# Strassen's algorithm for both projections of a mixture of low-rank experts, as a pipeline two pairs ahead

### Which function is being tuned?

```python
def _L0_ffn_ref(x, A, B, Wr):
    ...
    xf = x.reshape(-1, x.shape[-1])
    scores = xf @ Wr.T
    top_vals, top_idx = jax.lax.top_k(scores, TOPK)
    gates = jax.nn.softmax(top_vals, axis=-1)
    G = jnp.zeros((N, K), xf.dtype).at[jnp.arange(N)[:, None], top_idx].set(gates)
    h = jnp.einsum('nd,krd->nkr', xf, A)
    out = jnp.einsum('nkr,kdr->nd', h * G[:, :, None], B)
    return (out * SCALING).reshape(*prefix, -1)
...
x = x + _L0_ffn_ref(_layernorm(x, axis=-1), L0_ffn_A, L0_ffn_B, L0_ffn_Wr)
```

### Which lines change?

One level of Strassen's algorithm in Winograd's form takes the place of both products: the two batches of a pair are the two rows of blocks, the halves of the channels the two columns. Seven products of 128 x 512 by 512 x 512 (four matmuls each) replace eight. The sums of the weights' blocks are made once at the start, those of `wa` on VectorE and those of `wb` on GpSimd; the sums of x's and h's blocks for each pair on GpSimd; the combinations of the products on VectorE, with the first product copied out by ScalarE. The residual moves from VectorE to GpSimd. The router scores stay plain products. TensorE's order becomes a pipeline: up(j), with the transposes and scores of pair j+2 between two of its products, then the transposes of h of pair j+1, then down(j+2). The sums for the next stage are made in place in `blocks`, two early and two late in a step, and the blocks of a pair are loaded only after the sums of the pair before are stored.

```diff
+MX11, MX12, MX22, MX21, MXS1, MXS2, MXS4 = range(7)
+MXS3 = MX21
+MB11, MB21, MB22, MB12, MT1, MT2, MT4 = range(7)
+MT3 = MB12
+M_PRODUCTS = [(MX11, MB11), (MX12, MB21), (MXS2, MT2), (MXS3, MT3), (MXS1, MT1), (MX22, MT4), (MXS4, MB22)]
+M_SUMS_NEEDED = {2: 2, 3: 3, 5: 4, 6: 4}
+M_TU2, M_T11, M_TU3, M_T22, M_TV, M_T21, M_T12 = range(1, 8)
+M_TAKES = 7
+M_PARTS = [(0, 0, MX11), (1, 1, MX22), (1, 0, MX21), (0, 1, MX12)]
+DOWN_BANKS = [7, 4, 5, 6, 7, 4, 5]
+UP_BANKS = [4, 5, 6, 7, 4, 5, 6]
+M_TAKEN_AT = [None, M_T11, M_TU2, M_TU3, M_TV, M_T21, M_T12]
...
+def each_step_two_ahead(engine, body):
+
+    body(0, 2)
+    with engine.Fori(1, PAIRS - 2) as j:
+        body(j, 2)
+    body(PAIRS - 2, 1)
+    body(PAIRS - 1, 0)
...
-        sums = sb("sums", [P, 4, HALF_K])
...
                 norm.load(sp, 0)
-
-                load_columns(sp, wa, w_a, columns(ER + EXPERTS)[::-1], wa_loaded[::-1])
-                load_columns(sp, wb, w_b, columns(D), wb_loaded)
-
-                def body(it, more):
-                    if more:
-                        norm.load(sp, it + 1)
-                    if not is_first(it):
-                        sp.wait_ge(sums_made, it)
+                sp.dma_start(ident[:, :], eye).then_inc(ident_loaded, 16)
+                sp.dma_start(wr[:, :, :], w_a.rearrange("(c p) n -> p c n", p=P)[:, :, ER:ER + EXPERTS]).then_inc(wr_loaded, 16)
+                load_blocks(wa, w_a, wa_loaded)
+                norm.load(sp, 1)
+                load_blocks(wb, w_b, wb_loaded)
+
+                def body(j, left):
+                    if left == 2:
+                        norm.load(sp, j + 2)
+                    if not is_first(j):
+                        sp.wait_ge(sums_stored, 64 * j)
                     for n in range(2):
                         sp.dma_start(blocks[:, n, :, :],
-                                     rows(w_gu, it, n).rearrange("p (k n) -> p k n", k=2)).then_inc(blocks_full, 16)
+                                     rows(w_gu, j, n).rearrange("p (k n) -> p k n", k=2)).then_inc(blocks_full, 16)
                     for p in range(2):
-                        sp.wait_ge(x_tile[p].free, x_tile[p].turn(it))
-                        sp.dma_start(xr[:, p, :], rows(x_in, it, p)).then_inc(x_tile[p].full, 16)
-                    for p in range(2):
-                        sp.wait_ge(y_ready[p], it + 1)
-                        sp.dma_start(rows(x_out, it, p), xr[:, p, :]).then_inc(x_tile[p].free, 16)
-                    sp.wait_ge(sums_made, it + 1)
-                    sp.dma_start(w_sums[bass.ds(it * (4 * P), 4 * P), :].rearrange("(t p) n -> p t n", p=P),
-                                 sums[:, :, :]).then_inc(sums_stored, 16)
-
-                each_step_from_one(sp, body)
-                sp.wait_ge(sums_stored, 16 * PAIRS)
+                        sp.wait_ge(x_tile[p].free, x_tile[p].turn(j))
+                        sp.dma_start(xr[:, p, :], rows(x_in, j, p)).then_inc(x_tile[p].full, 16)
+                    for p in (1, 0):
+                        sp.wait_ge(y_ready[p], 2 * (j + 1))
+                        sp.dma_start(rows(x_out, j, p), xr[:, p, :]).then_inc(x_tile[p].free, 16)
+
+
+                    for t, (n, k) in enumerate(((0, 0), (1, 1), (1, 0), (0, 1))):
+                        sp.wait_ge(sums_made, 4 * j + (1, 3, 2, 4)[t])
+                        sp.dma_start(w_sums[bass.ds(j * (4 * P) + t * P, P), :], blocks[:, n, k, :]).then_inc(sums_stored, 16)
+
+                each_step_two_ahead(sp, body)
...
+                def sums_of(a, ready):
+
+                    nc.gpsimd.tensor_tensor(a[:, MXS1, :, :], a[:, MX21, :, :], a[:, MX22, :, :], ALU.add).then_inc(ready, 1)
+                    pool.drain()
+                    nc.gpsimd.tensor_tensor(a[:, MXS2, :, :], a[:, MXS1, :, :], a[:, MX11, :, :], ALU.subtract).then_inc(ready, 1)
+                    nc.gpsimd.tensor_tensor(a[:, MXS3, :, :], a[:, MX11, :, :], a[:, MX21, :, :], ALU.subtract).then_inc(ready, 1)
+                    pool.drain()
+                    nc.gpsimd.tensor_tensor(a[:, MXS4, :, :], a[:, MX12, :, :], a[:, MXS2, :, :], ALU.subtract).then_inc(ready, 1)
+
+                def x_sums(j):
+                    pool.wait_ge(xT_ready, 4 * (j + 1))
+                    pool.wait_ge(scores_full, 2 * (j + 1))
+                    sums_of(xT, xs_ready)
+
+                def h_sums(j):
+                    pool.wait_ge(hT_ready, 4 * (j + 1))
+                    sums_of(hT, hs_ready)
+
+                def residual(j):
+                    for n, (p, i, part) in enumerate(((0, 0, u1), (1, 1, t22), (1, 0, u3), (0, 1, u2))):
+                        if n < 2:
+                            pool.wait_ge(x_tile[p].full, x_tile[p].turn(j))
+                        pool.wait_ge(up_taken, M_TAKES * j + (M_T11, M_T22, M_T21, M_T12)[n])
+                        out = xr[:, p, i * BANK:(i + 1) * BANK]
+                        nc.gpsimd.tensor_tensor(out, out, part[:, :], ALU.add).then_inc(added, 1)
+                        pool.drain().then_inc(y_ready[p], 1)
+
+                def block_sums(j, first):
+
+                    b11, b21 = blocks[:, 0, 0, :], blocks[:, 0, 1, :]
+                    b12, b22 = blocks[:, 1, 0, :], blocks[:, 1, 1, :]
+                    if first:
+                        pool.wait_ge(blocks_full, 32 * (j + 1))
+                        nc.gpsimd.tensor_tensor(b11, b12, b11, ALU.subtract).then_inc(sums_made, 1)
+                        pool.drain()
+                        nc.gpsimd.tensor_tensor(b12, b22, b12, ALU.subtract).then_inc(sums_made, 1)
+                        pool.drain()
+                    else:
+                        nc.gpsimd.tensor_tensor(b22, b22, b11, ALU.subtract).then_inc(sums_made, 1)
+                        pool.drain()
+                        nc.gpsimd.tensor_tensor(b21, b21, b22, ALU.subtract).then_inc(sums_made, 1)
+                        pool.drain()
+
                 pool.memset(norm.nhalf[:, :], -0.5).then_inc(made, 1)
                 pool.wait_ge(made, 1)
                 norm.pool(pool, 0)
-
-                def body(it, more):
-                    b11, b21 = blocks[:, 0, 0, :], blocks[:, 0, 1, :]
-                    b12, b22 = blocks[:, 1, 0, :], blocks[:, 1, 1, :]
-                    t1, t2, t3, t4 = (sums[:, t, :] for t in range(4))
-                    pool.wait_ge(blocks_full, 32 * (it + 1))
-                    if not is_first(it):
-                        pool.wait_ge(sums_stored, 16 * it)
-                    nc.gpsimd.tensor_tensor(t1, b12, b11, ALU.subtract)
-                    nc.gpsimd.tensor_tensor(t3, b22, b12, ALU.subtract)
-                    pool.drain()
-                    nc.gpsimd.tensor_tensor(t2, b22, t1, ALU.subtract)
-                    pool.drain()
-                    nc.gpsimd.tensor_tensor(t4, b21, t2, ALU.subtract).then_inc(sums_made, 1)
-                    if more:
-                        norm.pool(pool, it + 1)
-
-                each_step_from_one(pool, body)
+                x_sums(0)
+                norm.pool(pool, 1)
+                for i in range(4):
+                    pool.wait_ge(wb_loaded[i], 16)
+                nc.gpsimd.tensor_tensor(wb[:, MT1, :, :], wb[:, MB12, :, :], wb[:, MB11, :, :], ALU.subtract)
+                pool.drain()
+                nc.gpsimd.tensor_tensor(wb[:, MT2, :, :], wb[:, MB22, :, :], wb[:, MT1, :, :], ALU.subtract)
+                nc.gpsimd.tensor_tensor(wb[:, MT3, :, :], wb[:, MB22, :, :], wb[:, MB12, :, :], ALU.subtract)
+                pool.drain()
+                nc.gpsimd.tensor_tensor(wb[:, MT4, :, :], wb[:, MB21, :, :], wb[:, MT2, :, :], ALU.subtract)
+                pool.drain().then_inc(wb_made, 1)
+                h_sums(0)
+                x_sums(1)
+
+                def body(j, left):
+                    if left == 2:
+                        norm.pool(pool, j + 2)
+                    block_sums(j, True)
+                    if left == 2:
+                        x_sums(j + 2)
+                    residual(j)
+                    if left:
+                        h_sums(j + 1)
+                    block_sums(j, False)
+
+                each_step_two_ahead(pool, body)
...
+                def combine(j, banks, k, out, sums, full, taken):
+
+                    v.wait_ge(full, M_TAKES * j + (k + 1))
+                    nc.vector.tensor_tensor(out, sums, PS[:, banks[k], :], ALU.add).then_inc(taken, 1)
+
+                def weigh(p, i):
+
+                    part = h[:, p, i * BANK:(i + 1) * BANK].rearrange("p (e r) -> p e r", r=RANK)
+                    n = BANK // RANK
+                    nc.vector.tensor_tensor(part, part, gate[:, p, i * n:(i + 1) * n].unsqueeze(2).to_broadcast([P, n, RANK]),
+                                            ALU.mult).then_inc(h_ready, 1)
...
+                def up(j, between):
+
+                    full, taken = up_full, up_taken
+                    v.wait_ge(up_first, j + 1)
```

(294 more changed lines are left out.)

68 lines of the change are left out of this document (21 added, 47 removed).

### Where does the old version spend its time?

How to read it: one execution, slowest core, us unless ns; L and a number is a source line. 1 busy time by engine, 2 the same in 40 slices (tenths; PEclk the granted TensorE clock), 3 DMA queues, 4 the chain that set the end, 5 groups by cost and what they waited for, 6 DMA issues and landing times. The chain is left out here.

```text
span 4697.1 us, 60086 instructions
## 1 busy us (share of the span) xinstructions
PE 4248.2 (90%) x19474; PEld 2376.8 (51%) x19474; DVE 2667.1 (57%) x6107; ACT 1833.7 (39%) x3507; POOL 353.3 (8%) x334
## 2 busy tenths in 40 slices
PE   8999997988887999979588999999999897997898
PEld 4554554666663444446345555555656453443444
DVE  4454553666562212228788776868787806887222
ACT  2343342655561000016476555646474502332000
POOL 0000000000001212210001010101011000000111
PEclk9999998999998999989799999999999998999999
DMA  3010101111113332268366777686958454443221
GB/s 132 28 40 27 40 27 44 55 56 55 56 37 139 145 145 115 110 249 301 100 215 218 230 255 260 216 293 198 314 196 295 159 201 137 134 147 113 107 76 67
DMA packets 167479, 673.31 MB, mean 143 GB/s; under 512 B 19410, under 2 KB 21331, under 8 KB 165203
## 3 DMA queue, kind: packets, MB, share of 16 engines
q1 hardware_dynamic: 167250, 670.36, 41.7%
HBM read 572.24 MB, written 72.88 MB: 137 GB/s over the span
## 5 line engine op out<-in xcount | busy, mean ns | idle before, releaser
L1987 PE MATMUL g_ps<-g_ring,g_xT 128*128 128x344 f32 x3584 | 1064.0, 459 | 70.4 <-ACT g_u L1874 19.8
L1987 PEld LDWEIGHTS g_ps<-g_ring,g_xT 128*128 128x128 f32 x3584 | 687.4, 193 | 438.7 <-issue 37.2
L2058 PE MATMUL g_ps<-g_ring,g_sT 128*128 128x512 f32 (+1 forms) x1408 | 610.7, 593 | 2.7 <-ACTq L1905 1.8
L1892 ACT ACTIVATE g_spare_act<-g_high,g_small 128x1504 bf16<-128x1504 uint16 x256 | 394.3, 1541 | 252.1 <-DVE g_small L1686 195.2
L1892 ACT ACTIVATE g_spare_act<-g_low,g_small 128x1504 bf16<-128x1504 uint16 x256 | 394.2, 1540 | 126.7 <-DVE g_small L1686 115.6
L2058 PEld LDWEIGHTS g_ps<-g_ring,g_sT 128*128 128x128 f32 (+1 forms) x1408 | 265.0, 190 | 336.0 <-issue 330.6
L1659 DVE TENSOR_SCALAR_CACHE_REDUCE g_spare<-g_low,g_small 128x1248 uint16<-128x1248 uint16 x256 | 376.8, 1509 | 15.6 <-issue 5.5
L1659 DVE TENSOR_SCALAR_CACHE_REDUCE g_spare<-g_high,g_small 128x1248 uint16<-128x1248 uint16 x256 | 376.4, 1508 | 2.5
L593 PE MATMUL a_ps<-a_wqkv,a_xT 128*128 128x512 f32 x768 | 337.6, 593 | 0.0
L1367 PE MATMUL m_ps<-m_wa,m_xT 128*128 128x512 f32 (+1 forms) x768 | 256.1, 494 | 12.4 <-ACTq L1340 12.4
L529 ACT ACTIVATE a_probs<-a_ps,a_nmax 128x128 f32<-128x128 f32 x512 | 181.3, 366 | 215.8 <-DVE a_nmax L438 207.6
(11 more groups left out here) (246 smaller groups left out, 5427.5 us busy)
## 6 DMA issues: line engine op xcount, KB each, us to landing
g_ring<-w_sums SPq DMA_DIRECT2D x256, 688.0 KB, 5.0
g_ring<-in_w_gu SPq DMA_DIRECT2D x192, 688.0 KB, 5.1
g_ring<-in_w_down SPq DMA_DIRECT2D x160, 512.0 KB, 3.6
m_blocks<-in_w_gu SPq DMA_DIRECT2D x16, 1376.0 KB, 9.1
w_sums<-m_sums SPq DMA_DIRECT2D x8, 2752.0 KB, 9.9
c_vf<-c_vf SPq DMA_DIRECT2D x64, 256.0 KB, 3.8
a_xn<-in_x SPq DMA_DIRECT2D x16, 512.0 KB, 4.0
a_xr<-in_x SPq DMA_DIRECT2D x16, 512.0 KB, 3.6
```

The source lines that it names most:

```text
L1892: nc.scalar.activation(spare_act[:, p, :], keys[:, p, DVE_COLS:I], ACT.Sign, scale=-1.0, bias=trial[:, p:p + 1], accum_out=signs[:, p:p + 1])
L1987: last = nc.tensor.matmul(PS[:, bank, 0:WIDE], xT[:, half, a, c, :], ring[:, slot, c * WIDE:(c + 1) * WIDE], start=(c == 0), stop=(c == HC ...
L2058: last = nc.tensor.matmul(PS[:, 2 * p + own, :], sT[0:q, p, c, :], ring[0:q, slot, h * BANK:(h + 1) * BANK], start=(c == 0), stop=(c == le ...
```

### How fast was the old version?

| | |
|---|---|
| median of 3 runs | 4707.01 us (4696.8 to 4714.73) |
| profiled execution: its time, and its span in the trace | 4699.14 us, 4697.1 us |
| TensorE (PE) busy | 4248.2 us, 90% of the span |
| its weight loads (PEld) busy, beside the matmuls | 2376.8 us, 51% |
| VectorE (DVE) busy | 2667.1 us, 57% |
| ScalarE (ACT) busy | 1833.7 us, 39% |
| GpSimd (POOL) busy | 353.3 us, 8% |
| mixture, from its first TensorE instruction to its last | 1452.7 to 2004.3 us of the span |

### Faster or slower?

Change in run time: -1.5%.

| | before | after |
|---|---|---|
| median, same chip | 4701.91 us (4691.18 to 4714.73, 4 runs) | 4634.36 us (4625.65 to 4637.24, 4 runs) |
| ratio to before | 1 | 0.985 (95% interval 0.9834 to 0.9866) |
| profiled execution: time, span | 4699.14, 4697.1 us | 4636.07, 4633.9 us |
| mixture's first TensorE instruction to the next stage's first | 1452.73 to 2027.27: 574.5 us | 1459.39 to 1964.72: 505.3 us |
| TensorE, VectorE, ScalarE, GpSimd busy | 4248.2, 2667.1, 1833.7, 353.3 us | 4190.0, 2764.8, 1842.1, 498.7 us |

The kernel is 67.6 us faster, by the medians. In the traces the stretch of the mixture lost 69.2 us. The stages ahead of it, which the change doesn't touch, ended 6.7 us later in the execution profiled after, and behind it the two spans agree within a microsecond (2669.8 and 2669.2 us to the end), so the spans differ by 63.2 us.

What follows compares the result with a forecast made beforehand. The prediction took TensorE to bound the kernel in the mixture's stage. Its terms, -56 - 25 + 10 + 17 = -54 us, gave 4655 us, range 4632 to 4690, with faster at 0.84.

Steps and rivals of the forecast that it cites:

- Eight products become seven, 56 us: Both projections in the mixture: 56 instead of 64 wide matmuls per pair save 7.0 us a pair, 56 us in eight pairs.
- 25 us of TensorE's idle time are won back: Mixture's pipeline: TensorE gets other work while ScalarE copies and VectorE weighs; 25 us of the stage's idle time saved.
- VectorE and GpSimd have room, so the additions don't limit a pair: Steady pair of about 60 us: additions leave GpSimd at some 28 us and VectorE under 30, so neither limits.
- The way in which the kernel would have been slower: GpSimd's x sums behind block loads hold TensorE some 10 us in every pair: about 4735 us; slower had chance 0.06.
- 10 us given back at the start: Mixture's start: GpSimd's four second-weight sums, 18 us, precede x sums the second pair's third product needs; about 10 us lost.
- 17 us given back at the end: Mixture's tail: last blocks load after earlier stores, then sums, residual and last store follow; about 17 us longer.

### Why was the forecast too small?

The forecast was 4655 us (4632 to 4690), from a sum of -54 us; the kernel came to 4634.36, and the sum in the trace is -69. It was right that the kernel gets faster and that TensorE bounds the stage; the sum missed in three of its four terms. That it missed by 15 us and not by more is in part luck, as the misses partly cancel: 21 us more were won from TensorE's idle time, 9 more given back at the start, 5 less at the end.

**The main cause of the outcome is TensorE's time for a pair of batches: 68.47 us before, 55.83 after, 101 us over eight pairs.** Of it 6.87 us a pair, 55 in all, is the dropped product: with an eighth product put back into the new pipeline a pair took 62.70 us. The other 5.8 us a pair, 46 in all, is the order of TensorE's work with its drains (waits until TensorE has emptied): with the old 64 plain matmuls, reordered so that transposes stand well ahead of what needs them and no drain follows a block, a pair took 62.95 us, 5.5 of the 5.8, and the kernel 4656.15 against 4701.38. How much of this is order and how much drains, no run separates. Both ends gave 32 us back.

- *Eight products become seven, 56 us.* Right: 16 records fewer at 0.429 us, 6.87 us a pair, 55 in all.
- *25 us of TensorE's idle time are won back.* This is the step that failed most: it was 46. The trace of before had 4.5 us idle in a pair of 68.5 (busy 63.93), 36 us in eight pairs, and the forecast took 25 of them without a row for the discount. The other 10 us stood under "busy": a block of 32 wide records was shown as 14.00 us long where back to back 32 records take 13.7, and a group of eight transposes of h as 1.09 us where 16 in a row take 1.75. What a pair needs was to be read from the distance between starts of records in an undisturbed run of them, times their number (in the kernel before, the weight loads inside a block start 0.43 us apart): 128 wide records at 0.429 us, 3.5 us of scores and 4.1 us of transposes make 62.5, which was to be set against the 68.5 between pairs. With eight products in the new pipeline the whole pair took 62.70 us. The Trainium skill's page "Perfetto Trace Analysis", section "Identifying the Most-Contended Engine", says of TensorE that matmul busy share is not a good measure of how close it is to its roofline. These runs agree: the same 64 wide matmuls with transposes and scores were shown as 63.93 us busy before, 1.2 more than that whole pair took.
- *VectorE and GpSimd have room, so the additions don't limit a pair.* Right: 23.9 and 29.2 us busy of 55.8, and no row of TensorE waits in a steady pair. The way in which the kernel would have been slower, x sums held behind block loads in every pair, did not occur.
- *10 us given back at the start, for sums of x's blocks (x sums) that wait behind the weight's sums.* Wrong in the place and half the size: that wait was 1.99 us. The start cost 19.4 us, of which 10.4 is a wait for VectorE, whose gate operations stood still beside GpSimd's operations of 4.5 us on the second weight, and 2.7 the lower clock behind it (16 records in 9.81 us, not 7.08, at a granted clock of 0.72); beside the 2.0 for the x sums that leaves some 4 us, whose parts stay open. With these sums in pieces of 512 columns the wait was gone and the kernel took 4623.1 us; but VectorE came 1.9 us earlier to its gates in that execution and was through before the first piece began, so it is not shown that the pieces removed the wait. In that execution some 3.5 us went to a lower clock a little later, without such a wait.
- *17 us given back at the end.* Right in mechanism, somewhat too large: the block sums, the residual and the last store stand behind the last product, and TensorE's gap to the next stage grew from 22.9 to 35.4 us, by 12.5.

With the measured sizes: -55 - 46 + 19.4 + 12.5 = -69.

With both ends charged to it, Strassen's algorithm is thus the smaller part of what the kernel kept: the reordered plain kernel, which has neither of the longer ends, was at 4656.15 us, 45 under its own kernel before, so the change as a whole is some 22 us beyond what the reordering gave: 55 from the products, less the 32 of start and tail.

### What carries over to other kernels?

Before dropping work from the engine that sets the end, compare the length of its period with the number of its instructions times their pitch, the distance between two starts in an undisturbed run: what lies between the two is there to be won without dropping anything, here 5.8 us of 68.5, and most of a gain that looks like the new algorithm's may be that. A pipeline's ends are paid once and an algorithm's setup with them, so with eight periods they took 32 of 101 us; look for what else the engines that make the setup hold up. Work that was early before (here the sums for the next stage) must not end up behind the last product.

### What did the runs show of the hardware?

Several of VectorE's operations on SBUF alone stood until a GpSimd operation on SBUF beside them had ended: `SCALAR_TENSOR_TENSOR` on 64 columns took 4.17 us instead of 0.21, two `TENSOR_SCALAR` 8.54 instead of 0.42, and the gating of h (two inputs in SBUF) up to 4.67 instead of 0.69 where an eighth product was put back, while GpSimd worked on 2048 columns for 4.5 us. It was not so for all: `MATCH_REPLACE8` (0.21 us) and `RECIPROCAL` (two in 0.22), also on SBUF alone, ran beside the same operations at their usual length, and combinations with one operand in PSUM stayed at 0.69 us. It held in the other direction too: GpSimd's sums of 512 columns took 3.11 and 3.31 us, not 1.26, while VectorE worked on 2048 columns of the first weight. In steady pairs one of VectorE's two norm operations (`TENSOR_SCALAR`, 1024 columns) went from 0.81 us to 3.57 beside a block sum of GpSimd, and cost nothing there. The Trainium skill's page "GPSIMD Engine Reference", section "8. Key points", says of GpSimd: "Shares its SBUF interfaces with VectorE — contention with DVE instructions in a 2-port perf mode or with two SBUF inputs"; the trace agrees for the operations with two inputs in SBUF (4.17 us for 0.21). The price in these rows is the rest of the other engine's operation, not a slower rate: the gating of h that took 4.67 us ended 0.5 us behind GpSimd's operation.
